# Four chained attention layers on 8 cores: a new order of every engine's work and of the first loads

## What was changed

Every number of PLACES is new, for TensorE, ScalarE, VectorE and GpSimd. No step is added, dropped or given to another engine. In TensorE's first steps the order was XT0, Q0, XT1, K0, Q1, L0, K1, XT2, S0, XT3 (the number is the lane); it becomes XT0, K0, XT1, Q0, K1, XT2, XT3, L0, Q1, S0. The loads of SyncE change in their first seven entries. Of the PLACES below only TensorE's first stage (attention 0) and last stage (attention 5) are shown:

```diff
     "PE": (
-        {"XT att": (0, 3, 15, 19), "K": (4, 14, 27, 43), "Q": (2, 5, 32, 48), "L": (8, 38, 52, 99),
-         "S": (17, 45, 68, 108), "TP 1": (46, 95, 105, 136), "V": (55, 82, 104, 116), "TP 0": (39, 69, 132, 166),
-         "TP 3": (54, 78, 110, 141), "TP 2": (57, 87, 128, 171), "PV": (77, 101, 145, 181), "E1": (98, 129, 169, 213),
-         "CT": (23, 91, 173, 231)},
+        {"XT att": (3, 11, 18, 19), "K": (10, 14, 46, 40), "Q": (13, 25, 53, 71), "L": (22, 33, 61, 88),
+         "S": (28, 57, 69, 96), "TP 1": (59, 74, 128, 167), "V": (50, 63, 72, 107), "TP 0": (47, 92, 133, 135),
+         "TP 3": (60, 79, 134, 126), "TP 2": (54, 85, 87, 137), "PV": (67, 99, 155, 190), "E1": (70, 117, 168, 199),
+         "CT": (32, 89, 147, 247)},
...
-        {"K": (797, 538, 568, 945), "XT att": (871, 908, 981, 1036), "Q": (927, 926, 988, 1039),
-         "S": (948, 929, 1019, 1044), "TP 0": (1029, 1042, 1077, 1085), "TP 3": (1043, 1034, 1079, 1101),
-         "V": (1022, 831, 1075, 1038), "TP 1": (1031, 1033, 1054, 1104), "TP 2": (1030, 1020, 1056, 1098),
-         "PV": (1047, 1048, 1102, 1114), "E3": (1074, 1093, 1106, 1116)},
+        {"K": (696, 498, 589, 753), "XT att": (881, 925, 960, 1036), "Q": (931, 930, 971, 1039),
+         "S": (947, 935, 1001, 1047), "TP 0": (1044, 1023, 1063, 1104), "TP 3": (1026, 1013, 1058, 1109),
+         "V": (1034, 923, 1037, 1060), "TP 1": (1011, 1004, 1077, 1105), "TP 2": (1046, 1006, 1059, 1100),
+         "PV": (1053, 1048, 1107, 1117), "E3": (1099, 1062, 1111, 1118)},
...
-    orders["SP"] = ([("x", 0), ("weight", "q0"), ("weight", "k0"), ("x", 1), ("weight", "v0"), ("x", 2), ("x", 3),
+    orders["SP"] = ([("x", 0), ("weight", "k0"), ("x", 1), ("weight", "q0"), ("x", 2), ("x", 3), ("weight", "v0"),
                      ("causal", 0), ("biases", 0), ("rows", "first"), ("context", 0), ("weight", "q1"), ("weight", "k1"),
```

More of the change, by code:

```diff
@@ L182 @@
     "DVE": (
[12 rows of a table removed]
-         "LN end att": (454, 498, 603, 669)},
[10 rows of a table removed]
-         "LN att": (859, 894, 978, 1032), "LN end att": (866, 897, 979, 1037)},
[4 rows of a table removed]
-        {"start steps": 10, "start scales": 220, "BT ln1b": 207, "start rows": 159, "start masks": 315, "BT lnfb": 287},
[12 rows of a table added]
+         "LN end att": (476, 520, 593, 677)},
[10 rows of a table added]
+         "LN att": (864, 932, 981, 1022), "LN end att": (871, 933, 983, 1025)},
[4 rows of a table added]
+        {"start steps": 9, "start scales": 298, "BT ln1b": 246, "start rows": 197, "start masks": 312, "BT lnfb": 257},
@@ L212 @@
     ),
     "POOL": (
-        {"q0": (22, 28, 58, 59), "seen0": (1, 36, 60, 210), "rstd att": (61, 150, 194, 214),
-         "seen1": (65, 170, 197, 267)},
-        {"token mask": (111, 177, 209, 277), "q0": (143, 183, 215, 304), "spread": (144, 212, 263, 342),
-         "rstd att": (264, 271, 335, 467), "add ff": (265, 296, 355, 476), "rstd ff": (272, 298, 385, 527)},
-        {"add att": (294, 402, 409, 549), "scale 0": (347, 407, 491, 636), "scale 3": (364, 435, 463, 588),
-         "scale 1": (379, 428, 487, 578), "scale 2": (399, 434, 460, 560), "rstd att": (457, 485, 559, 673)},
@@ L220 @@
-        {"spread": (377, 387, 547, 528), "add att": (514, 530, 604, 801), "scale 2": (539, 555, 738, 746),
-         "scale 1": (529, 558, 733, 768), "scale 3": (502, 557, 686, 742), "scale 0": (545, 551, 663, 744),
-         "rstd att": (562, 608, 741, 834), "add ff": (661, 680, 762, 880), "rstd ff": (662, 732, 788, 923)},
-        {"add att": (876, 794, 918, 952), "scale 3": (754, 810, 916, 951), "scale 2": (760, 877, 934, 966),
-         "scale 0": (771, 808, 879, 946), "scale 1": (755, 822, 932, 943), "rstd att": (878, 942, 963, 1027)},
@@ L225 @@
-        {"spread": (896, 681, 873, 956), "scale 0": (1023, 1035, 1070, 1078), "scale 3": (990, 1003, 1076, 1086),
-         "scale 1": (1016, 961, 1071, 1090), "scale 2": (1005, 1000, 1069, 1081), "add att": (1072, 949, 967, 1091),
-         "rstd att": (1100, 1092, 1107, 1108)},
+        {"q0": (6, 80, 81, 97), "seen0": (82, 90, 121, 161), "rstd att": (102, 132, 169, 198),
+         "seen1": (103, 151, 200, 239)},
+        {"token mask": (109, 153, 211, 241), "q0": (112, 154, 212, 291), "spread": (139, 191, 249, 318),
+         "rstd att": (238, 260, 305, 422), "add ff": (252, 264, 320, 436), "rstd ff": (262, 290, 365, 455)},
@@ new lines @@
+        {"add att": (275, 426, 465, 614), "scale 0": (370, 413, 450, 645), "scale 3": (319, 410, 449, 629),
+         "scale 1": (355, 374, 428, 647), "scale 2": (322, 402, 429, 643), "rstd att": (411, 447, 557, 684)},
+        {"spread": (421, 405, 448, 621), "add att": (488, 494, 634, 773), "scale 2": (451, 556, 658, 730),
+         "scale 1": (462, 613, 650, 736), "scale 3": (466, 552, 687, 760), "scale 0": (453, 611, 689, 758),
+         "rstd att": (616, 644, 720, 789), "add ff": (626, 646, 735, 847), "rstd ff": (662, 692, 788, 856)},
@@ new lines @@
+        {"add att": (731, 785, 901, 961), "scale 3": (754, 787, 876, 900), "scale 2": (747, 854, 859, 898),
+         "scale 0": (761, 823, 875, 907), "scale 1": (744, 816, 857, 895), "rstd att": (829, 893, 903, 1021)},
+        {"spread": (855, 679, 701, 1054), "scale 0": (1045, 942, 1073, 1080), "scale 3": (990, 996, 1070, 1082),
+         "scale 1": (980, 934, 1076, 1081), "scale 2": (1007, 918, 1072, 1079), "add att": (997, 1027, 1069, 1074),
+         "rstd att": (1094, 1086, 1097, 1113)},
```

## The computation

```python
def _mha(x, kv, Wq, Wk, Wv, mask, causal):        # layer 0, attentions 0 and 1
    Q = einsum('bsd,hdk->bhsk', x, Wq) * m;  K, V = (same with kv)
    energy = einsum('bhsk,bhtk->bhst', Q, K)
    lengths = sum(energy[:, :, 0, :] != 0, axis=-1)
    energy = where(cols >= lengths, -inf, energy); if causal: where(cols > rows, -inf, energy)
    return einsum('bhst,bhtk->bhsk', softmax(energy / sqrt(dk)), V) * m
# layer 0: x = LN(x + mha(x, x)); x = LN(x + mha(x, ctx)); x = LN(x + fc2(relu(fc1(x))))
# layer 1: x = LN(x + mha(x, x, mask) @ wo + bo); x = LN(x + mha(x, ctx, mask) @ wo + bo)
#          x = LN(x + gelu(x @ ff_w1 + ff_b1) @ ff_w2 + ff_b2)      (ff width 1024)
# layer 2: x = LN(x + attention(x, ctx) @ Wo + bo)                  (heads of 64 columns)
# layer 3: x = LN(x + attention(x, ctx) @ W_o.T + b_o)              (heads of 16 columns)
```

## The kernel as it stood

| | before |
|---|---|
| median of 3 runs | 297.01 us (295.8 to 297.81) |
| profiled execution: time, span of its slowest core | 296.0 us, 294.3 us |
| TensorE matmuls | 284.8 us busy, 97% of the span |
| TensorE weight loads | 247.0 us, 84% |
| VectorE, ScalarE, GpSimd | 224.0 us (76%), 223.7 us (76%), 133.5 us (45%) |
| granted TensorE clock, mean of each core | 0.994 to 0.999 |
| chain that ended last | 92% of it on TensorE, 3% VectorE, 2% DMA |

### One profiled run, no edit

The page is one execution under the profiler, slowest core; times in us unless marked ns, Lnnn a source line. Parts: engine busy times, 40 slices in busy tenths (PEclk is TensorE's granted clock), DMA queues, the critical chain, the costliest instruction groups (busy, mean ns, idle before and its releaser), DMA issues.

```text
span 294.3 us, 7886 instructions; the slowest of 8 cores (293.3 to 294.3 us)
## 1 busy us (share of the span) xinstructions
PE 284.8 (97%) x2968; PEld 247.0 (84%) x2968; DVE 224.0 (76%) x733; ACT 223.7 (76%) x697; POOL 133.5 (45%) x204
## 2 busy tenths in 40 slices
PE   7999999999999999999999999999999999999992
PEld 4988889989875888888999899999887897879881
DVE  4599898976999999999566286683527358999885
ACT  2499999788869999987996776975456059777880
POOL 3110244345266667876524313463306316285772
PEclk9999999999999999999999999999999999999999
DMA  7999993001000000500004000000000000000002
GB/s 166 286 329 319 341 326 136 2 1 39 1 2 0 2 4 0 145 2 0 3 3 143 2 0 2 0 2 3 1 2 0 2 1 2 0 2 3 2 0 71
DMA packets 8821, 17.30 MB, mean 59 GB/s; under 512 B 848, under 2 KB 5712, under 8 KB 8144
## 3 DMA queue, kind: packets, MB, share of 16 engines
q1 hardware_dynamic: 8784, 16.80, 18.2%
HBM read 16.28 MB, written 0.52 MB: 57 GB/s over the span
## 4 chain that ended last, share of the span: by engine, by line
PE 92%; DVE 3%; DMA 2%; issue 1%; SPq 0%; ACT 0%; POOLq 0%; POOL 0%; DVEq 0%
PE bank L700 52%; PE bank L705 16%; PE bank L837 7%; PE bank L879 4%; PE bank L710 3%; PE bank L822 3%; PE bank L904 3%; PE bank L868 2%; DMA X<-x 2%; DVE bank L1269 1%; PE bank L854 1%; DVE length_mask L1248 0%; DVE nmax L1269 0%; SPq L618 0%; DVE stats L1329 0%
## 5 line engine op out<-in xcount | busy, mean ns | idle before, releaser
L1048 ACT ACTIVATE Pr<-bank,nmax 128x128 f32<-128x128 f32 x384 | 109.9, 424 | 11.4 <-DVE nmax L1273 10.9
L1457 POOL TENSOR_TENSOR Pr<-Pr,prec 128x512 f32<-128x512 f32 x64 | 65.8, 1039 | 32.4 <-DVE prec L1288 32.2
L1057 ACT ACTIVATE Pr<-bank 128x512 f32<-128x512 f32 x96 | 58.3, 656 | 10.0 <-PE bank L705 9.8
L700 PE MATMUL bank<-XT,W 128*128 128x128 f32 x512 | 64.5, 277 | 0.0
L700 PEld LDWEIGHTS bank<-XT,W 128*128 128x128 f32 x512 | 61.9, 194 | 2.9 <-issue 2.1
L705 PE MATMUL bank<-C,Pr 128*128 128x128 f32 x384 | 54.6, 276 | 0.0
L1273 DVE TENSOR_REDUCE nmax<-bank 128x4 f32<-128x512 f32 x64 | 40.9, 680 | 16.0 <-PE bank L822 10.0
L1280 DVE TENSOR_REDUCE psum<-Pr 128x4 f32<-128x512 f32 x64 | 43.1, 674 | 11.9 <-ACT Pr L1048 11.6
L705 PEld LDWEIGHTS bank<-C,Pr 128*128 128x128 f32 x384 | 43.6, 141 | 7.7 <-issue 4.2
L1429 POOL TENSOR_SCALAR rstd<-mv 128x1 f32<-128x1 f32 x32 | 6.1, 191 | 79.1 <-DVE mv L1334 78.4
L837 PE MATMUL bank<-K,Q 32*128 32x256 f32 x320 | 22.9, 399 | 1.9 <-ACT H L1084 0.9
(11 more groups left out here) (111 smaller groups left out, 464.9 us busy)
## 6 DMA issues: line engine op xcount, KB each, us to landing
RV<-row_vec SPq DMA_DIRECT2D x1, 2304.0 KB, 17.2
W<-w_q SPq DMA_DIRECT2D x5, 256.0 KB, 15.5
W<-w_k SPq DMA_DIRECT2D x5, 256.0 KB, 9.2
W<-w_v SPq DMA_DIRECT2D x5, 256.0 KB, 9.0
W<-w_k SPq DMA_DIRECT2D x1, 1024.0 KB, 17.7
W<-w_v SPq DMA_DIRECT2D x1, 1024.0 KB, 19.4
W<-w_f SPq DMA_DIRECT2D x1, 1024.0 KB, 15.0
W<-w_g SPq DMA_DIRECT2D x1, 1024.0 KB, 15.5
```

The source lines that it names most:

```text
L700: last = pe.matmul(dst, a, b, start=(k == 0), stop=(k == len(lhsTs) - 1))
L1048: last = act.activation(p[:, i * P:(i + 1) * P], scores_of(u)[:, i * P:(i + 1) * P], ACT.Exp, bias=nm[:, i:i + 1], scale=sign)
L1057: act.activation(p[:, :], tile_of(it)[:, :], ACT.Copy).then_inc(tile_act, 1)
L1457: pool.tensor_tensor(p, p, on_ring(prec, "sums", u)[:, :].unsqueeze(2).to_broadcast([P, UH, P]), ALU.mult).then_inc(p_scaled, 1)
```

## A guess before measuring

The prediction took TensorE to bound the kernel, its 284.8 us of work unchanged. From 297.0 us it took 0.5 us for the start and added 0.3 us for new small waits: 296.8 us, 8 times in 10 between 294.3 and 300.3 us.

## Measured

The kernel now needs 0.67% less time.

| | before | after |
|---|---|---|
| device time, median of 9 runs each | 296.57 us | 294.73 us |
| ratio, 95% interval | | 0.9933 (0.9910 to 0.9956) |
| profiled execution: time, span of its slowest core | 296.0, 294.3 us | 294.53, 292.8 us |
| TensorE matmuls busy | 284.8 us | 284.1 us |
| VectorE, ScalarE, GpSimd busy | 224.0, 223.7, 133.5 us | 223.7, 223.6, 132.7 us |

The kernel became faster by 0.7%. The time lies inside the range of the prediction (294.3 to 300.3 us) and about 2 us under its centre of 296.8 us: the gain is nine times the 0.2 us of its sum. Of these 2 us, 0.4 us are no effect of the change: the sum began at 297.0 us, the median of three runs, and nine runs of the kernel before gave 296.57 us.

A forecast was written before the change was run, and what follows sets the result against it.

The forecast's parts named there:

- TensorE sets the end, and its work stays: Whole kernel: TensorE bounds the time; only the order moves, so its 284.8 us of work stay and only waits can shrink.
- the start: First steps: about 0.5 us of work moves into TensorE's 0.7 us wait for x1, 0.7 us gained at best.
- the tail: After 285 us, the last batch's output product, statistics, normalization and store: same chain in both orders, so 5.8 us idle stay.
- the middle: Between start and tail: the new order closes some TensorE waits and opens others, zero net, plus or minus 1.5 us.
- The way to the other side: VectorE or ScalarE work asked too early, 50 to 150 us: six more 0.9 us waits, 302 us; slower by over 1%: 0.19.

## Afterwards

### Why the prediction was right in direction and too small

**The main cause.** The largest part of the gain is one removed wait of TensorE at 88 us. The kernel before ran the feed-forward's first product of one lane and directly behind it the scores of another lane, which take the PSUM bank that this product had just filled. TensorE stood 0.92 us until ScalarE had evicted it. In the new order other ready work (values and keys, the second product, transposes of probabilities) stands between the two. The gain is measured by TensorE's lag: the time less the work done so far, every step counted at its commonest duration. In 80 to 90 us it grows by 1.2 us instead of 2.4 us, in 80 to 100 us by 1.9 us instead of 2.8 us, and at the end the two kernels are 1.3 us apart in it. Two runs bear on this. With the old order kept to about 98 us and the new one behind it, the 0.9 us wait stayed, and the ratio to the kernel before was 1.0018 (0.9995 to 1.0041). With the feed-forward's first product of the new kernel delayed until just ahead of its reader, a wait of 0.7 us came back, and the lag of 80 to 100 us rose from 1.9 to 2.6 us. That the removed wait is enough for the gain is not shown, as no old order with this wait taken out became faster.

**That TensorE sets the end, and its work stays:** right. The same steps ran, and the spans of the slowest core are 294.3 and 292.8 us. Busy time was 284.8 and 284.1 us, so 0.8 us of the difference of 1.5 us are idle time. The other 0.7 us are counted as busy, although no work was dropped; small gaps between steps, which busy time hides, are the likely reason.

**That the start gives 0.5 us:** wrong. The second lane's input was there earlier (its transpose started at 6.11 instead of 6.98 us, mean of the cores), but TensorE then stood 0.92 us for the query weights, against 0.7 us for that input before (slowest cores), and at 10 us both kernels had lost the same 7.1 us. The sum had counted the transpose that moved ahead of the wait, and not that the wait itself would end later: the query product started at 7.13 us, later than that transpose had before. With the new loads alone, in the old order, the kernel took 2.5 us more (cores 0 to 3), with a wait of 2.3 us for the query weights. With the old loads in the new order 0.3 us of the gain were left. The loads are a condition of the new order, and no gain of their own shows.

**That the tail stays:** right. TensorE was idle for 5.8 and 5.3 us after 285 us, but its last product started 6.1 us before the end in both kernels (mean of the cores).

**That the middle gives zero net, plus or minus 1.5 us:** this is the term that was mis-sized. It gave about 1.3 us, inside the margin, and that is all of the gain in lag. The row was in hand: the largest wait in the middle, 0.9 us of the scores for the feed-forward's evicted product, was read and was then set off against waits that a new order might open. It wasn't asked which neighbours the new places give to this scores step. They stand in the part of the diff that the excerpt leaves out: behind the feed-forward's first product come values, keys, the second product, transposes and only then the scores. The total came near because the start (0.5 us forecast, none measured) and the middle (none forecast, 1.3 us measured) missed in opposite directions, so that the range held is in part luck.

**The way to the other side**, an order that asks VectorE or ScalarE too early: it did not happen in the new kernel, but in every attempt to get the gain by a part of it. With the first half of a later attention's values moved between the product and the scores, and nothing else, the kernel took 1.0 us more (cores 0 to 3), with a new wait of 1.0 us for a normalization's end. With the scores behind both feed-forward products it took 1.8 us more. With the maxima and exponentials of these scores moved too, on VectorE and ScalarE, the ratio was 1.0027 (0.9992 to 1.0062). In this last one ScalarE was busy for 3.75 us of 84 to 90 us, as before (3.74 us), and in the new kernel for 5.24 us. The reason is in ScalarE's own order: in the kernel before, and in all three attempts, the eviction of the feed-forward's first product stands ahead of the four units of exponentials of another lane's scores, and ScalarE stood 1.7 us for it. In the new kernel two units of exponentials run first, and this wait is gone. That the gain needs this second change is likely, but no run changed it alone.

**What stays open.** The device time fell by 1.8 us between the medians and TensorE's lag by 1.3 us. In the two profiled executions the mean of the core spans is 293.7 and 292.4 us, also 1.3 us apart, and the interval of the ratio reaches down to 1.3 us. So the rest may lie in how far the slowest core stands above the mean, which no run settles. About 0.7 us of lag are won beyond 100 us and 0.3 us lost up to 80 us; no run takes these apart. Which of the many changed places, as a smallest set, is enough for the gain was not found: no kernel with a part of the new order showed it in its time.

### What to carry to other kernels

When only an order changes, look up the largest waits of the old trace and ask of each which steps the new order puts between the producer and the one that waited; here this would have pointed to the largest part of the gain. Look at the evicting engine's order too: here ScalarE stood 1.7 us for the same product. TensorE stood 0.7 to 0.9 us where nothing lay between a product and the step that took its bank or read its result, and not at all with 1.8 us of other work between. So about 1 us of ready work is wanted there, as an estimate from these waits, and it must not delay a chain that a later step needs. An order tuned over several engines is one piece: of its parts, and of halves of the two orders joined, none was clearly faster than the old order, and five of nine were slower by 0.3 to 2%. The order of the loads has to follow the order of use.

### What the runs showed of the hardware that was not expected

A wait of TensorE cost more than its length where the granted clock fell behind it. With the old order kept to about 80 us and the new one behind it, TensorE on core 7 waited 2.66 us from about 85 us on (us; busy time of PE, PEld, DVE, ACT, POOL; PEclk, the granted clock; DMA share; GB/s):

```profile
84.00:86.00 2.00, 0.98 (x9) 0.79 (x7) 1.25 (x4) 0.65 (x3) 0.00 (x0) 1.00 0.00 0
86.00:88.00 2.00, 0.35 (x2) 0.31 (x2) 1.89 (x6) 0.75 (x2) 1.71 (x4) 0.91 0.00 0
88.00:90.00 2.00, 2.00 (x18) 1.39 (x20) 1.55 (x4) 1.14 (x4) 1.92 (x4) 0.50 0.00 0
90.00:92.00 2.00, 2.00 (x14) 1.28 (x7) 1.19 (x2) 0.47 (x2) 1.92 (x3) 0.50 0.00 0
92.00:96.00 4.00, 4.00 (x22) 3.74 (x21) 2.20 (x6) 3.58 (x14) 1.29 (x2) 0.69 0.00 0
96.00:100.00 4.00, 3.56 (x34) 2.71 (x33) 3.86 (x13) 2.73 (x9) 0.85 (x3) 1.00 0.00 0
```

Behind the wait the granted clock is 0.50 (1.2 instead of 2.4 GHz) for 88 to 92 us and 0.69 on average for 92 to 96 us. A product of eight 128x128 matmuls took 1.91 us at 91.63 us and 1.05 us at 94.77 us. TensorE's lag of 80 to 100 us was about 4 us more in this kernel than in the kernel before. The Trainium skill's page TensorE: Matmul & The Clock Gate, section HAM oscillation — how this bites in real kernels, tells of this: work after a long idle gap starts on the lowered clock; the trace agrees, with 0.50 behind a wait of 2.66 us. The waits of 1.0 us (values moved between product and scores) and 1.8 us (scores behind both products) left the granted clock of their stretches at 1.00.
